# Expert blocks whose pad places gather distinct rows, with gates made during the first expert duos

## The diff under test

Three things are changed. Place p of a block that no pick fills now gathers token p: `token_id` holds the token's number plus one, so that a sum of 0 marks a pad place, and two instructions make `token_of` from that. The gates are no longer made in the first stage: the exponentials of the logits and their sums are made on ScalarE from the tile's logits less their maximum, and the four multiplications, the sums over experts and the division are done by VectorE in the second stage, one pick each in duos 2 to 5. GpSimd does none of these multiplications any more; the two multiplications for the places that it did go to VectorE. And the two blocks of a duo alternate row by row in `slot_y` (row 2p is place p of the first block, row 2p + 1 that of the second), with `slots` worked out accordingly. The diff leaves out the hunks that only declare semaphores.

```diff
--- before.py
+++ after.py
@@ -89,6 +89,9 @@
         o_var = sbuf(whole, "o_var", [P, TT])
         o_rstd = sbuf(whole, "o_rstd", [P, TT])
         sh_raw = sbuf(whole, "sh_raw", [P, WS])
+        score_sum = sbuf(whole, "score_sum", [P, TILES])
+        picked = sbuf(whole, "picked", [P, TILES, TOPK])
+        row = sbuf(whole, "row", [P, 3, TILES])
         token_of = sbuf(whole, "token_of", [P, NB], U32)
 
         attention = ExitStack()
@@ -111,6 +114,11 @@
         task_t = sbuf(prep, "task_t", [B * ND, P])
         rbias_b = sbuf(prep, "rbias_b", [P, E])
         iota_b = sbuf(prep, "iota_b", [P, P])
+        pad_row = sbuf(prep, "pad_row", [P, 1])
+        pad_of = sbuf(prep, "pad_of", [P, NB])
+        duo_i = sbuf(prep, "duo_i", [P, TILES, TOPK], I32)
+        duo_f = sbuf(prep, "duo_f", [P, TILES, TOPK])
+        twice_f = sbuf(prep, "twice_f", [P, TILES, TOPK])
         iota_h = sbuf(prep, "iota_h", [P, P], F16)
         token_id = sbuf(prep, "token_id", [P, TILES])
         block_i = sbuf(prep, "block_i", [P, TILES, TOPK], I32)
@@ -151,13 +159,15 @@
         starts = sbuf(prep, "starts", [P, E])
         begun = sbuf(prep, "begun", [P, E])
         slot_f = sbuf(prep, "slot_f", [P, TILES, TOPK])
-        picked = sbuf(prep, "picked", [P, TILES, TOPK])
-        row = sbuf(prep, "row", [P, 3, TILES])
+        less_max = sbuf(prep, "less_max", [P, TILES])
         block_no = sbuf(prep, "block_no", [P, 1])
         owner = sbuf(prep, "owner", [P, 1])
 
         picks_b = [attn_out[:, 2 * k:2 * k + 2, :].bitcast(BF16).rearrange("p a (t e) -> p (a t) e", e=E) for k in range(TOPK + 3)]
         hit, mask_part, mask_b = picks_b[:TOPK], picks_b[TOPK:TOPK + 2], picks_b[TOPK + 2]
+
+
+        scores, product = (attn_out[:, 2 * TOPK + TOPK * k:2 * TOPK + TOPK * (k + 1), :].rearrange("p a (t e) -> p (a t) e", e=E) for k in range(2))
 
         prep_ps = ExitStack()
         ps_token = psum(prep_ps, "ps_token", [P, NB])
...
@@ -286,8 +292,12 @@
 
                 act.wait_ge(task_turned, 1)
                 nc.scalar.activation(task_t[:, :], ps_task_t, ACT.Copy).then_inc(task_kept, 1)
-                act.wait_ge(choice_sub, 1)
-                nc.scalar.activation(raw_logits[:, :, :], raw_logits[:, :, :], ACT.Exp).then_inc(choice_exp, 1)
+
+                act.wait_ge(less_ready, 1)
+                act.wait_ge(places_ready, 1)
+                for t in range(TILES):
+                    nc.scalar.activation(scores[:, t, :], raw_logits[:, t, :], ACT.Exp, bias=less_max[:, t:t + 1],
+                                         accum_out=score_sum[:, t:t + 1]).then_inc(scores_ready, 1)
 
             @block.gpsimd
             def _(pool):
@@ -300,16 +310,6 @@
                     nc.gpsimd.tensor_tensor(rstd[:, of], var_eps[:, of], half_row[:, of], ALU.pow).then_inc(rstd_ready, 1)
                 pool.wait_ge(var_ready, 3)
                 nc.gpsimd.tensor_tensor(again[:, :], var_again[:, :], half_row[:, :], ALU.pow)
-                pool.wait_ge(row_max, 1)
-                nc.gpsimd.tensor_tensor(raw_logits[:, :, :], raw_logits[:, :, :], bcast(row[:, 0, :].unsqueeze(2), [P, TILES, E]), ALU.subtract).then_inc(choice_sub, 1)
-
-                pool.wait_ge(places_ready, 1)
-                for k in range(2, TOPK):
-                    nc.gpsimd.tensor_tensor(part[k], hit[k], choice[:, :, :], ALU.mult).then_inc(place_parts, 1)
-                pool.wait_ge(choice_exp, 1)
-                pool.wait_ge(scores_free, 1)
-                for k in range(TOPK):
-                    nc.gpsimd.tensor_tensor(part[k], hit[k], raw_logits[:, :, :], ALU.mult).then_inc(score_parts, 1)
 
             @block.tensor
             def _(pe):
@@ -416,7 +416,9 @@
                 nc.vector.tensor_scalar(eps_k[:, :], var_again[:, :], L2_EPS / SCALE, None, ALU.mult)
 
                 dve.wait_ge(const_loaded, 16 * CONSTS)
-                nc.vector.tensor_scalar(token_id[:, :], iota_b[:, 0:TILES], float(P), block_no[:, 0:1], ALU.mult, ALU.add)
+
+                then(nc.vector.tensor_scalar(pad_row[:, :], block_no[:, :], 1.0, None, ALU.add))
+                nc.vector.tensor_scalar(token_id[:, :], iota_b[:, 0:TILES], float(P), pad_row[:, 0:1], ALU.mult, ALU.add)
 
                 dve.wait_ge(task_done, 1)
                 then(nc.vector.tensor_tensor(task[:, :, :], ps_task, bcast(b2_b[:, :].unsqueeze(1), [P, B, ND]), ALU.add))
@@ -434,7 +436,6 @@
                     last = nc.vector.tensor_tensor(logits4[:, :, t, :], logits4[:, :, t, :], ps_dom, ALU.add)
                 then(last)
                 then(nc.vector.tensor_tensor(choice[:, :, :], raw_logits[:, :, :], bcast(rbias_b[:, :].unsqueeze(1), [P, TILES, E]), ALU.add))
-                nc.vector.tensor_reduce(row[:, 0, :], raw_logits[:, :, :], AX_X, ALU.max).then_inc(row_max, 1)
 
                 for t in range(TILES):
                     last = nc.vector.max(top[:, t, :], choice[:, t, :])
@@ -468,10 +469,8 @@
                         then(last)
                 last.then_inc(mask_ready, 1)
 
-                def pick_scores(ks):
-                    for k in ks:
-                        dve.wait_ge(score_parts, k + 1)
-                        nc.vector.tensor_reduce(picked[:, :, k], part[k], AX_X, ALU.add).then_inc(scores_summed, 1)
+                then(nc.vector.tensor_reduce(row[:, 0, :], raw_logits[:, :, :], AX_X, ALU.max))
+                nc.vector.tensor_scalar(less_max[:, :], row[:, 0, :], -1.0, None, ALU.mult).then_inc(less_ready, 1)
 
                 dve.wait_ge(ranked, 1)
                 then(nc.vector.tensor_scalar(count_i[:, :], ps_count, float(P - 1), None, ALU.add))
@@ -487,15 +486,12 @@
                 nc.vector.tensor_reduce(owner[:, :], begun[:, 1:E], AX_X, ALU.add).then_inc(owner_ready, 1)
 
                 dve.wait_ge(places_ready, 1)
-                for k in range(2):
+                for k in range(TOPK):
                     last = nc.vector.tensor_tensor(part[k], hit[k], choice[:, :, :], ALU.mult)
                 then(last)
                 for k in range(TOPK):
-                    if k >= 2:
-                        dve.wait_ge(place_parts, k - 1)
                     last = nc.vector.tensor_reduce(slot_f[:, :, k], part[k], AX_X, ALU.add)
                 then(last)
-                nc.vector.tensor_copy(slots[:, :, :], slot_f[:, :, :]).then_inc(scores_free, 1)
                 then(nc.vector.tensor_copy(slot_i[:, :, :], slot_f[:, :, :]))
                 then(nc.vector.tensor_scalar(block_i[:, :, :], slot_i[:, :, :], 7, None, ALU.arith_shift_right))
                 then(nc.vector.tensor_copy(block_f[:, :, :], block_i[:, :, :]))
@@ -509,16 +505,14 @@
                 dve.wait_ge(owners_done, 1)
                 nc.vector.tensor_copy(owners[:, :], ps_owner)
 
-                dve.wait_ge(choice_exp, 1)
-                nc.vector.tensor_reduce(row[:, 1, :], raw_logits[:, :, :], AX_X, ALU.add)
-                pick_scores(range(TOPK))
-                dve.wait_ge(scores_summed, TOPK)
-                then(nc.vector.tensor_reduce(row[:, 0, :], picked[:, :, :], AX_X, ALU.add))
-                then(nc.vector.scalar_tensor_tensor(row[:, 2, :], row[:, 1, :], 1e-8, row[:, 0, :], ALU.mult, ALU.add))
-                then(nc.vector.reciprocal(row[:, 1, :], row[:, 2, :]))
-                nc.vector.tensor_tensor(gates[:, :, :], picked[:, :, :], bcast(row[:, 1, :].unsqueeze(2), [P, TILES, TOPK]), ALU.mult)
+
+                then(nc.vector.tensor_scalar(duo_i[:, :, :], slot_i[:, :, :], 8, None, ALU.arith_shift_right))
+                then(nc.vector.tensor_copy(duo_f[:, :, :], duo_i[:, :, :]))
+                then(nc.vector.scalar_tensor_tensor(twice_f[:, :, :], place_f[:, :, :], 2.0, block_f[:, :, :], ALU.mult, ALU.add))
+                nc.vector.scalar_tensor_tensor(slots[:, :, :], duo_f[:, :, :], 2.0 * P - 2.0, twice_f[:, :, :], ALU.mult, ALU.add)
                 dve.wait_ge(tokens_done, 1)
-                nc.vector.tensor_copy(token_of[:, :], ps_token[:, :])
+                then(nc.vector.tensor_scalar(pad_of[:, :], ps_token[:, :], 0.0, pad_row[:, 0:1], ALU.is_equal, ALU.mult))
+                nc.vector.scalar_tensor_tensor(token_of[:, :], ps_token[:, :], -1.0, pad_of[:, :], ALU.add, ALU.add)
         prep_ps.close()
         prep.close()
 
@@ -750,7 +744,7 @@
                     if on(d, 3):
 
                         act.wait_ge(y_copied, d - 2)
-                        dst = slot_y.rearrange("(j k p) d -> j p k d", k=2, p=P)
+                        dst = slot_y.rearrange("(j p k) d -> j p k d", k=2, p=P)
                         dst = dst[d - 3] if isinstance(d, int) else dst[bass.ds(d - 3, 1)].rearrange("j p k d -> p (j k) d")
                         act.dma_start(dst, y_out[:, (i + 1) % WBUF, :, :]).then_inc(y_stored[(i + 1) % WBUF], 16)
                 duos(act, step, 3)
@@ -775,9 +769,29 @@
                     dve.wait_ge(sh_hi_ready, k + 1)
```

(30 more changed lines are left out.)

## The computation

```python
xn = layernorm(x)                      # x (8, 256, 256), 2048 tokens of 256
s  = attention(xn, ...)                # 16 heads of 128, one k/v head, out projection, layernorm
flat = xn.reshape(n, d)
logits = flat @ Wr.T + 0.5 * dom       # 64 experts
scores = softmax(logits)
_, topk_idx = top_k(logits + router_bias, 4)
topk_scores = take_along_axis(scores, topk_idx)
topk_scores = topk_scores / (topk_scores.sum(-1) + 1e-8)
combine = zeros((n, E)).at[arange(n)[:, None], topk_idx].add(topk_scores)
h = silu(einsum('nd,edf->enf', flat, Wg)) * einsum('nd,edf->enf', flat, Wu)   # F = 64
out = einsum('enf,efd->nd', h * combine.T[:, :, None], Wd)
for i in range(2):                     # shared experts, H = 256
    out = out + (silu(flat @ Sg[i]) * (flat @ Su[i])) @ Sd[i]
return x + s * silu(out)
```

## Where the time went without the edit

| | us |
|---|---|
| median of 3 runs (lowest, highest) | 908.55 (902.02, 909.28) |
| the profiled execution: its time | 907.7 |
| the profiled execution: its span | 905.9 |
| first stage, from the span's start | until 119 |
| experts | 119 to 384 |
| attention | 384 to 906 |

### One profiled run, no edit

How to read it: one execution, slowest core, us unless ns; L and a number is a source line. 1 busy time by engine, 2 the same in 40 slices (tenths; PEclk the granted TensorE clock), 3 DMA queues, 4 the chain that set the end, 5 groups by cost and what they waited for, 6 DMA issues and landing times. The chain is left out here.

```text
span 905.9 us, 16839 instructions
## 1 busy us (share of the span) xinstructions
PE 725.2 (80%) x5094; PEld 634.9 (70%) x5095; DVE 688.0 (76%) x1284; ACT 452.5 (50%) x1152; POOL 501.2 (55%) x425
## 2 busy tenths in 40 slices
PE   2700349999997976768988888988899999999994
PEld 2600239989997965756777776876688888888873
DVE  5089956656665533449999999999989889798895
ACT  1400034434433322246666666666677677776761
POOL 1106056555555432058888977977756566555651
PEclk9855569999999989879999999999999999999997
DMA  6100049899999999412213222222112111111211
GB/s 225 59 0 0 0 142 285 268 285 282 297 285 225 191 206 181 146 29 71 64 61 81 66 77 76 62 78 73 49 48 59 42 55 35 47 47 41 48 52 59
DMA packets 68047, 99.65 MB, mean 110 GB/s; under 512 B 9473, under 2 KB 51457, under 8 KB 67873
## 3 DMA queue, kind: packets, MB, share of 16 engines
q1 hardware_dynamic: 39344, 56.51, 20.6%
q0 software_dynamic: 9216, 25.18, 12.7%
q10 hardware_dynamic: 19440, 17.41, 5.6%
HBM read 77.96 MB, written 21.10 MB: 109 GB/s over the span
## 5 line engine op out<-in xcount | busy, mean ns | idle before, releaser
L767 POOL DMA_INDIRECT x_in<-xn_rows,token_of x128 | 121.3, 948 | 140.3 <-PE ps_x L679 85.8
L1383 POOL TENSOR_TENSOR pair_lo<-pair_f,pair_hi 128x512 fp32r<-128x512 f32 x64 | 91.1, 1423 | 81.4 <-ACT pair_hi L1227 81.0
L806 DVE TENSOR_TENSOR he<-ps_gu,gate_e 64x256 f32<-64x256 f32 x128 | 54.7, 427 | 102.9 <-ACT gate_e L745 101.4
L1367 POOL DMA_INDIRECT sh_raw<-slot_y,slots x64 | 88.8, 1387 | 46.0 <-POOLq L608 34.7
L1197 ACT ACTIVATE w_f<-ps_s 128x1024 f32<-128x1024 f32 x64 | 65.7, 1026 | 81.1 <-PE ps_s L1057 81.1
L1330 DVE TENSOR_TENSOR ot_lo<-ot_f,ot_hi 128x512 fp32r<-128x512 f32 x64 | 97.1, 1516 | 1.4 <-ACT ot_hi L1221 1.4
L692 PE MATMUL ps_gu<-xe,we 128*128 128x128 f32 x512 | 71.6, 285 | 23.8 <-issue 18.8
L1378 POOL TENSOR_TENSOR pair_f<-w_f 128x512 f32<-128x512 f32 x64 | 83.1, 1298 | 13.7 <-ACT w_f L1197 12.2
L1396 POOL TENSOR_TENSOR q_scale<-q_var,minus_half 128x4 f32<-128x4 f32 x64 | 73.4, 1147 | 28.0 <-DVE q_var L1342 26.8
L1323 DVE TENSOR_TENSOR w_lo<-w_f,w_hi 128x1024 fp32r<-128x1024 f32 x64 | 84.5, 1320 | 1.5 <-ACT w_hi L1205 1.4
L692 PEld LDWEIGHTS ps_gu<-xe,we 128*128 128x128 f32 x512 | 64.9, 199 | 26.3 <-issue 21.8
(11 more groups left out here) (217 smaller groups left out, 2249.2 us busy)
## 6 DMA issues: line engine op xcount, KB each, us to landing
we<-w_expert SPq DMA_DIRECT2D x128, 192.0 KB, 4.4
slot_y<-y_out ACTq DMA_DIRECT2D x64, 256.0 KB, 5.3
rec_b<-rec_line SPq DMA_DIRECT2D x64, 256.0 KB, 3.3
wa_raw<-w_attn SPq DMA_DIRECT2D x16, 272.0 KB, 5.5
x_sb<-x SPq DMA_DIRECT2D x8, 256.0 KB, 5.4
xn_rows<-x_sb SPq DMA_DIRECT2D x2, 1024.0 KB, 4.6
x_in<-xn_rows,token_of POOLq DMA_INDIRECT x128
x_back<-x SPq DMA_DIRECT2D x8, 256.0 KB, 3.8
```

What stands on the lines that cost most here:

```text
L767: nc.gpsimd.indirect_dma_start(x_in[:, i, k, :], None, xn_rows, bass.IndirectOffsetOnAxis(token_of[:, 2 * d + k:2 * d + k + 1], 0)).then_i ...
L1367: nc.gpsimd.indirect_dma_start(picks[:, i, k, :], None, slot_y, bass.IndirectOffsetOnAxis(slots[:, at, k:k + 1], 0)).then_inc(picked_in[i] ...
L1383: nc.gpsimd.tensor_tensor(pair_lo[:, :], pair_f[:, :], pair_hi[:, :].bitcast(F32), ALU.subtract).then_inc(pair_lo_ready, 1)
```

## Expected

The prediction took VectorE's chain ending the first stage, and repeated token 0 gathers delaying weights in the last 18 duos, as the bounds. Its terms summed to about minus 43 us, giving 865 us, 852 to 886 in 8 of 10 cases.

## On the chip

New time over old: 0.951, so faster.

The kernel after the change takes 863.32 us (median of 4 runs, 859.78 to 865.08), the kernel before 908.74 us on the same chip: a ratio of 0.951, with a 95% interval from 0.947 to 0.955. The profiled execution took 863.67 us, with a span of 861.8 us.

A forecast was written before the change was run, and what follows sets the result against it.

The forecast's parts named there:

- The last duos: Last 18 of 64 duos: with distinct rows they take 61 us instead of 94, minus 31 to 33 us.
- The rival that the prediction named: 128 neighbouring rows as slow as one, and gate steps stalling early duos by 20 us: about 918 us; slower 0.02.
- The middle duos: Duos between the early and last ones: bound by TensorE, gaining perhaps 2 us.
- The first stage: End of first stage, VectorE's chain: pick reductions and GpSimd's multiplications go, about 1 us added; minus 12 to 15 us.
- The second and third part: First stage: GpSimd's multiplications gone from beside VectorE, with first one-hot operations and place products, minus 7 us.
- The early duos: Duos 2 to 5: about 2.3 us more VectorE work each, on 2.3 of 3.4 us in use; plus 4 us.
- The alternating rows: Stores of the duos: packet sizes change, but the stores don't set the pace.

## Looking back

### Why the prediction was right, and which terms were off

The prediction was 865 us with a range of 852 to 886; the kernel takes 863.3 us, 45.4 us less than before. Its main step was right, and two of its terms were somewhat too small, in opposite directions.

**The last duos (predicted minus 31 to 33 us, measured minus 32.1 us).** This is the main cause of the result. Behind the last block in use, all 256 places of a duo gather token 0. The multiplications of duos 44 to 63 took 95.8 us in the kernel before, with single steps of 6.6 to 9.8 us between ordinary ones of 3.4; after the change the same stretch takes 63.7 us, all of it at the pace of TensorE. The prediction read the cause from the gathers' queue, which spent 62 us of engine time per MB from 210 to 270 us and 159 us from 290 to 330 us. It took every row gathered for the last 18 duos to be token 0. The queue's price rises later than that: it was 69 us per MB from 262 to 278 us and 115 us from 278 to 290 us, and the gathers of duo 48 are issued at 278 us. So duos of pads alone begin at about duo 48 (an estimate), and the duos just ahead of it suffer because their weights share the engines with gathers that are issued four to five duos ahead. With the distinct rows put alone into the kernel before, that stretch took 63.7 us and the price was 57 us per MB. With the distinct rows taken out of the kernel after, and one row that isn't token 0 in their place, the stretch took 85.5 us and the price was 142 us per MB. So the price is that of one row read over and over, for both rows tried. The weights were expert 63's in every duo of pads alone in all these kernels, so reading the same weights again wasn't the cause. Nor did it have a price of its own: in the kernel before the weights' queue (q1) took 50 us of engine time per MB from 210 to 270 us and 53 us from 290 to 330 us, and the stores' queue (q10) 45 us in both. The rival that the prediction named, that a block of neighbouring rows read again for every pad block is as slow as one row, did not come true: with distinct rows the last duos cost 57 to 62 us per MB.

How a dear gather holds up TensorE shows in the waits: in the kernel before TensorE idled 21.5 us ahead of the up products, which need the weights, and the median time of a weights' DMA from issue to landing was 7.7 us from 290 to 330 us and 4.3 us from 210 to 270 us. The profile names no releaser for 18.8 of the 21.5 us, but it has the landing of the weights for every fourth duo. Those of duo 53, issued at 314.6 and 315.1 us, took 10.3 and 16.2 us; the second landed at 331.3 us, and the up products started right then. The first line is of the weights' DMAs issued from 314.5 to 315.5 us, the second of TensorE's timeline:

```profile
DMA to landing us min/median/max: 10.3/13.3/16.2
...
331.40 1.13 PE L692 MATMUL ps_gu<-xe,we 128*128 128x128 f32 x8 [1.54 <-ACT xe L740]
```

ScalarE's copy of the rows (`xe`), to which the profile puts down this wait, had ended at 330.5 us. In the kernel whose pads all gather token 1024 the same is seen at duo 49: weights landed at 298.0 us, 17.0 us after their issue, and the up products started at 298.06 us. The gathers are issued by GpSimd and the weights by the sync engine. The Trainium skill (DMA: Bandwidth & Descriptors, section "Issuing engines are not separate DMA queues") says that DMAs begun by different engines run on the same 16 DMA engines and interleave there. This trace agrees: one queue's share rose from 29.1% to 52.4%, and the other queue's transfers came late. Part of the loss was the clock. After the wait that ended at 293.5 us eight matmul instructions took 2.04 us at a granted clock of 0.50 (1.2 GHz), where they take 1.06 us at full speed (2.4 GHz), and the mean granted clock from 290 to 310 us was 0.83, between the two levels. Over the whole stretch of 95.8 us TensorE was busy 73.4 us with 512 matmul instructions that take 63.7 us in the kernel after; so some 22 of the 32.1 us were idle time, and some 10 us the lower clock after the waits. The prediction had no term for the clock, but it took its 94 us from the trace, which has it in them.

**The middle duos (predicted minus 2, measured minus 2.5 us).** They were bound by TensorE, before and after. Of the difference 1.6 us is one late duo of the kernel before, whose step took 5.0 us where the same step takes 3.4 after.

**The first stage (predicted minus 12 to 15 us, measured minus 15.4 us from the biased logits to the last of VectorE's steps in the stage, `token_of`).** Four parts make it up: 1.1 us ahead of the place products; 5.2 us from those to the place numbers (15.4 us before, 10.2 after); 3.7 us in the 128 one-hot operations (28.3 us, then 24.7); and 5.4 us behind them (7.1, then 1.7), where the gates had been. The second and third part were put at some 7 us together and gave 8.9. Most of that comes from GpSimd's standing beside VectorE: with two of four products each, the two engines needed 6.0 us for VectorE's two, and VectorE alone does all four in 4.6 us. Four small steps of VectorE took 2.0 to 2.2 us each beside GpSimd's four multiplications, and take 0.20 to 0.31 us in the kernel after. The Trainium skill (SBUF — State Buffer, section "Who interferes with whom") says that VectorE's two-port fast modes and its instructions with two SBUF inputs share a pair of ports with GpSimd, and that whichever issues first keeps it for its whole instruction while the other is blocked. This trace agrees: each of the four steps took about as long as one of the multiplications, 2.1 us.

**The early duos (predicted plus 4, measured plus 5.6 us).** This is the term that was too small. A multiplication of 1.23 us and a reduction of 1.22 us stand in front of VectorE's part of duos 2 to 5, and the last of these duos has four more steps. The estimate added 2.3 us to the 2.3 us that VectorE needs of a duo's 3.4 and so kept about 1 us a duo as loss (4.8 us for four duos by its own figures, put at 4). The added work was larger, 2.5 us in each of these duos and 3.5 us in the last, and the four duos were faster than 3.4 us before, 12.6 us together. So VectorE set the pace: it was busy 18.9 of the 19.7 us of these four steps, while TensorE was busy 15.3 us, where it had been busy all of the time before. The four steps from product to product that carry the added work took 4.1, 4.9, 5.6 and 5.1 us, where the same steps took 2.7, 2.7, 3.7 and 3.6 us before. Of these 7.1 us the two steps behind them gave 1.4 back. The kernel with the gates moved alone showed the same, 5.7 us lost in the early duos, and was 9.8 us faster in all than the kernel before. How much of the loss comes from the place of the work in the duo, ahead of the product that TensorE waits for, was not tried.

**The alternating rows (predicted: no effect).** Alone in the kernel before they gave a ratio of 1.001, with an interval from 0.997 to 1.004, although the stores' packets were halved.

**The sum.** The parts measured one by one on one chip give 27.8 for the distinct rows, 9.8 for the gates and 0.6 for the alternating rows, 38.2 us, against 45.4 us for the whole on another chip. Most of the difference of 7.2 us seems to be the repeated row, which cost 27 to 28 us in the last duos of the two kernels traced on the first of these chips and 32.1 us on the other. Each of these kernels was traced once and the whole change was never run on the first chip, so this stays an argument.

### What to carry to other kernels

Give the unused places of a gather different rows: here one row for all of them cost 27 to 32 us in the last 20 of 64 duos, and 4 to 16 rows were already enough. Look at a queue's engine time per MB in stretches rather than over the whole span, since a transfer that is dear only at the end is hidden in the mean (12.7% of the span for this queue). When work is moved off a serial stage into a pipelined one, count the engine's spare time in each step against the work put there. Here 2.5 us and more were put into steps of about 3.2 us on an engine that was busy two thirds of the time: of some 11 us of added work 7.1 us showed as delay, and 5.6 us stayed. Spreading it over more duos, or placing it behind the product that TensorE waits for, might cost less; neither was tried.

### What was not expected

A row read again and again costs little as long as it is a small part of the reads. In the middle of the stage, where part of the places were pads that read the one row, the queue took 60 to 63 us per MB in the kernels that repeat one row, and 51 to 64 us in those whose pads read 4, 16 or 128 rows. If about 96 of the 128 blocks are in use, as the rise at duo 48 suggests, a third of the places there are pads (an estimate). Where all places were pads, four rows in turn cost 70 us per MB and one row 142 to 159 us; shares between a third and all were not tried.

The start of the biased logits, ahead of all that was changed, lay between 41.1 and 47.7 us in the eight traces, the kernels with and without each part of the change on both sides. That is as large as the smaller effects studied here. The order follows TensorE's pace early in the stage: from 24 to 31 us it was busy nearly throughout in all eight traces, but did 54 to 64 matmul instructions in the four with the start at 41.1 to 43.9 us, and 36 or 37 in the four with 46.0 to 47.7 us. What set that pace stays open; the parts of the first stage are therefore counted here from that step and not from the span's start.
